# Largest source value per destination taken from the edge-count matrix, with the row gather moved beside it and into the weighted pass

## What was changed

`pass_phase` of kind "max" is no longer called. In its place stands `maximum_phase`. It takes the count matrix in 7 spans of 7 destination blocks (896 columns). For each span it goes over the 49 source blocks. ACT's queue loads the strip of 128 source rows x 896 counts into a ring of 8. For each head DVE takes the smaller of the count and the source's value, which was scaled below one beforehand (by a power of two in `shift_phase`), and keeps the running maximum in PSUM, one area of 896 columns per head. A count of at least one gives the value, a count of zero gives zero. After a span ACT copies the four areas to SBUF, PE turns them into PSUM bank 7 in pieces of four or three blocks, and DVE reduces each piece over the 128 sources while it works on the next span. At the end the maxima are scaled back.

Beside this POOL gathers the first 1152 columns (`AHEAD` = 288 quads) into `k.stage`, and SP stores them to `head_rows`. The table's store moves from `shift_phase` to ACT's queue in the new phase, between the first strip and the others. The remaining 512 columns are gathered by POOL inside the weighted pass, after the additions of the groups up to 800. SP stores these too, between its loads; its program and POOL's are now written out without a loop. The destination of the stores is the same; their source is contiguous (132 of 132 floats).

```diff
+AHEAD = 288
+LATE_GROUPS = 800
+STRIPS = 8
+MAX_BLOCKS = 7
+MAX_STRIP = MAX_BLOCKS * P
...
+    k.stage = k.big[:, STRIPS * MAX_STRIP:STRIPS * MAX_STRIP + BODY * A1].rearrange("p (m c) -> p m c", c=A1)
...
+def gather_quad(k, pool, kept, z, first):
+    if z >= first + QUARTERS:
+        pool.wait_ge(kept[z % QUARTERS], ((z - first) // QUARTERS) * 16)
+    for m in range(z * QUARTER, (z + 1) * QUARTER):
+        gather_column(k, pool, m)
...
+def store_quad(k, sp, kept, z):
+    for m in range(z * QUARTER, (z + 1) * QUARTER):
+        sp.wait_ge(k.gathered[m % BODY], k.gathered_base + (m // BODY + 1) * 16)
+    q = z % QUARTERS
+    sp.dma_start(k.head_rows_dram[:, z * QUARTER * A1:(z + 1) * QUARTER * A1].rearrange("p (m c) -> p m c", c=A1),
+                 k.stage[:, q * QUARTER:(q + 1) * QUARTER, :]).then_inc(kept[q], 16)
...
+def maximum_phase(nc, k):
...
+            pool.wait_ge(tabled, 32)
+            for z in range(AHEAD):
+                gather_quad(k, pool, kept, z, 0)
...
+            def copy_tops(c):
+                if c:
+                    act.wait_ge(turned, c * per)
+                act.wait_ge(taken, (c + 1) * NB * H1)
+                for h in range(H1):
+                    act.activation(sides[h], tops[h], ACT.Copy).then_inc(copied, 1)
+            load(0)
+            rows = k.tab_h_dram.rearrange("(b p) c -> p b c", p=P)
...
+                act.dma_start(rows[:, :, 0:C], k.h[:, :, :]).then_inc(tabled, 16)
+                act.dma_start(rows[:, :, C:A1], k.asrc[:, :, :]).then_inc(tabled, 16)
+            for m in range(1, len(steps)):
+                if m >= STRIPS:
+                    act.wait_ge(taken, (m - STRIPS + 1) * H1)
+                    if (m - STRIPS + 1) % NB == 0:
+                        copy_tops((m - STRIPS + 1) // NB - 1)
+                load(m)
...
+            for m, (c, src) in enumerate(steps):
+                dve.wait_ge(loaded[m % STRIPS], 16 * (m // STRIPS + 1))
+                strip = strips[m % STRIPS]
+                if src == 0 and c:
+                    dve.wait_ge(copied, c * H1)
+                for h in range(H1):
+                    if src == 0:
+                        ins = dve.tensor_scalar(tops[h], strip, k.small_asrc[:, src, h:h + 1], None, ALU.min)
+                    else:
+                        dve.wait_ge(taken, (m - 1) * H1 + h + 1)
+                        ins = dve.scalar_tensor_tensor(tops[h], strip, k.small_asrc[:, src, h:h + 1], tops[h],
+                                                       ALU.min, ALU.max)
+                    ins.then_inc(taken, 1)
+                if c and src % 4 == 3 and src // 4 < per:
+                    fold((c - 1) * per + src // 4)
+            for q in range(len(folds) - per, len(folds)):
+                fold(q)
...
-                with sp.Fori(1, IT) as i:
...
+                z = AHEAD
+                for y in range(T // QUARTER):
+                    while z < T // QUARTER and y >= (late_group(z) + 13) // 2 + QUARTERS:
+                        store_quad(k, sp, late_kept, z)
+                        z += 1
+                    if y >= AHEAD:
+                        sp.wait_ge(late_kept[y % QUARTERS], ((y - AHEAD) // QUARTERS + 1) * 16)
+                    if y >= QUARTERS:
+                        sp.wait_ge(matched, (y + 1) * (QUARTER // G) - GB)
+                    load_quarter(sp, y // QUARTERS, y % QUARTERS)
...
-                turns(pool, [({"gat": 6, "value": 3}[kind], add)])
...
+                for g in range(NG):
+                    add(g, g // GB, g % GB)
+                    while m < T and (m + 1 - AHEAD * QUARTER) * LATE_GROUPS <= (g + 1) * late:
+                        z = m // QUARTER
+                        if m % QUARTER == 0 and z >= AHEAD + QUARTERS:
+                            pool.wait_ge(late_kept[z % QUARTERS], (z - AHEAD) // QUARTERS * 16)
+                        gather_column(k, pool, m)
+                        m += 1
...
-                sp.dma_start(k.tab_a_dram.rearrange("(b p) c -> p b c", p=P), k.asrc[:, :, :])\
...
-        run(pass_phase, "gat_max", "dst", k.tab_h_dram, A1, "max")
+        run(maximum_phase)
```

More of the change, by code:

```diff
@@ L149, in allocate @@
     k.bias_dram = dram("bias", (P, T * H2))
-    k.tab_a_dram = dram("tab_a", (NP, H1))
     k.tab_h_dram = dram("tab_h", (NP, A1))
@@ L1378, in pass_phase, with late_group @@
     shares = k.wk[:, 256:256 + 2 * width].rearrange("p (s c) -> p s c", s=2) if pool_adds else None
+    late_kept = [k.sem(f"{n}late_kept{q}") for q in range(QUARTERS)]
+    late = T - AHEAD * QUARTER
+    def late_group(z):
+        return -(-((z + 1) * QUARTER - AHEAD * QUARTER) * LATE_GROUPS // late)
     with nc.Block() as block:
@@ L1998, in shift_phase @@
 def shift_phase(nc, k):
-    stored, to_store, room = k.sem("shift_stored"), k.sem("shift_to_store"), k.sem("shift_room")
     def src(dve, link, part):
-        link(dve, dve.tensor_reduce(part, k.asrc[:, :, :].rearrange("p b h -> p h b"), AX.X, ALU.min))
-        link(dve, dve.tensor_scalar(part, part, -1.0, None, ALU.mult))
+        by_head = k.asrc[:, :, :].rearrange("p b h -> p h b")
+        dve.tensor_reduce(part[:, H1:2 * H1], by_head, AX.X, ALU.max)
+        link(dve, dve.tensor_reduce(part[:, 0:H1], by_head, AX.X, ALU.min))
+        link(dve, dve.tensor_scalar(part[:, 0:H1], part[:, 0:H1], -1.0, None, ALU.mult))
     def use(dve, link):
@@ L2012, in use @@
         link(dve, dve.tensor_scalar(k.asrc[:, :, :], k.asrc[:, :, :], 0.0, None, ALU.max))
[L2013 to L2018, removed]
-                sp.dma_start(k.tab_a_dram.rearrange("(b p) c -> p b c", p=P), k.asrc[:, :, :])\
[L2020 to L2023, removed]
+        spread, bits, above, under = (k.tmp[:, 8 + m * H1:8 + (m + 1) * H1] for m in range(4))
+        link(dve, dve.tensor_tensor(spread, k.tmp[:, 0:H1], k.tmp[:, H1:2 * H1], ALU.add))
+        link(dve, dve.tensor_scalar(spread, spread, 1e-30, None, ALU.max))
+        link(dve, dve.tensor_scalar(bits.bitcast(I32), spread.bitcast(I32), 0x7F800000, None, ALU.bitwise_and))
+        link(dve, dve.tensor_scalar(above, bits, 2.0, None, ALU.mult))
+        link(dve, dve.reciprocal(under, above))
+        link(dve, dve.tensor_tensor(k.small_asrc, k.asrc[:, :, :], under.unsqueeze(1).to_broadcast([P, NB, H1]),
+                                    ALU.mult))
+        link(dve, copy(dve, k.top_scale, above))
+    extreme_phase(nc, k, "low", src, 2 * H1, use)
 def leaky(dve, link, out, rows, tmp):
```

73 lines of the change are left out of this document (67 added, 6 removed).

## The computation

```python
h = (x @ W).reshape(N, H, C)                    # H = 4, C = 32
a_src = jnp.einsum('nhc,hc->nh', h, att_src)
a_dst = jnp.einsum('nhc,hc->nh', h, att_dst)
e = jax.nn.leaky_relu(a_src[src] + a_dst[dst], 0.2)
m = jax.ops.segment_max(e, dst, num_segments=N)
e = jnp.exp(e - m[dst])
s = jax.ops.segment_sum(e, dst, num_segments=N)
alpha = e / (s[dst] + 1e-16)
out = jax.ops.segment_sum(h[src] * alpha[:, :, None], dst, num_segments=N)
```

## Baseline

| | us |
|---|---|
| median of 3 executions (12469.35 to 12510.95) | 12472.41 |
| the profiled execution's own time | 12476.63 |
| its span | 12474.8 |
| store of the table, from its first issue to the first gather | 5838.3 to 5875.7 |
| pass "max" to the first operation after it | 5875.7 to 7999.25 |
| weighted pass | 8010 to 9348 |

### Its profile

How to read it: one execution, slowest core, us unless ns; L and a number is a source line. 1 busy time by engine, 2 the same in 40 slices (tenths; PEclk the granted TensorE clock), 3 DMA queues, 4 the chain that set the end, 5 groups by cost and what they waited for, 6 DMA issues and landing times. The chain is left out here.

```text
span 12474.8 us, 230823 instructions
## 1 busy us (share of the span) xinstructions
PE 9053.7 (73%) x44536; PEld 6406.9 (51%) x44537; DVE 8246.8 (66%) x27123; ACT 4349.4 (35%) x13741; POOL 6822.3 (55%) x7337
## 2 busy tenths in 40 slices
PE   4888870067766459794777777799995777777498
PEld 4777760066666335452222222477774666666344
DVE  7999990078888940204777777788886776677601
ACT  0111110022222000102888888544443555555200
POOL 0777777777777730001777777433333777777200
PEclk9555555555555579897999999999997888888699
DMA  1000000157777658583444444533332333333277
GB/s 31 2 2 2 2 2 2 30 171 207 206 207 206 171 203 306 196 306 91 108 108 108 108 108 109 85 84 84 85 80 85 107 106 106 106 106 106 32 260 256
DMA packets 1388032, 1458.75 MB, mean 117 GB/s; under 512 B 259876, under 2 KB 1239808, under 8 KB 1349472
## 3 DMA queue, kind: packets, MB, share of 16 engines
q1 hardware_dynamic: 866640, 981.82, 25.1%
q0 software_dynamic: 234960, 339.86, 12.4%
q10 hardware_dynamic: 286272, 135.29, 3.7%
HBM read 1051.25 MB, written 404.95 MB: 117 GB/s over the span
## 5 line engine op out<-in xcount | busy, mean ns | idle before, releaser
L1447 POOL DMA_INDIRECT room<-tab_h,idx x1664 | 1574.5, 946 | 1731.3 <-POOLq L2486 1198.4
L1532 PE MATMUL banks<-acc,room 128*128 128x512 f32 x3328 | 1646.2, 619 | 513.9 <-ACT acc L1476 415.8
L2192 POOL DMA_INDIRECT big<-tab_kv,idx x1664 | 1597.7, 960 | 697.9 <-issue 477.0
L1476 ACT ACTIVATE acc<-ident,room 128x128 f32<-128x128 f32 x5824 | 1747.0, 387 | 435.4 <-DMA room<-tab_h,idx 414.9
L875 POOL DMA_INDIRECT by_dst<-x,h x1456 | 1549.7, 1064 | 453.2 <-issue 443.7
L875 POOL DMA_INDIRECT by_src<-big,h x1568 | 1506.0, 960 | 492.7 <-issue 477.8
L1532 PEld LDWEIGHTS banks<-acc,room 128*128 128x128 f32 x3328 | 573.7, 192 | 1585.6 <-issue 1338.6
L1579 DVE TENSOR_REDUCE room<-banks 128x4 f32<-128x1024 f32 x832 | 1018.8, 1225 | 470.3 <-PE banks L1532 454.0
L1171 DVE SCALAR_TENSOR_TENSOR acc<-acc,h,banks 128x128 f32<-128x128 f32 x3966 | 1084.5, 341 | 194.4 <-DMA cells<-acc 194.3
L1715 PE MATMUL banks<-big,h 128*128 128x448 f32 x2744 | 1036.6, 541 | 17.0 <-DMA big<-cells 17.0
L1746 DVE COPY acc<-banks 128x448 f32<-128x448 f32 x18 | 11.2, 625 | 1567.2 <-PE banks L1715 1565.6
(11 more groups left out here) (454 smaller groups left out, 17625.0 us busy)
## 6 DMA issues: line engine op xcount, KB each, us to landing
big<-cells SPq DMA_DIRECT2D x262, 1568.0 KB
cells<-acc SPq DMA_DIRECT2D x1985, 64.0 KB
cells<-acc ACTq DMA_DIRECT2D x1984, 64.0 KB
head_rows<-room SPq DMA_DIRECT2D x416, 264.0 KB, 3.2
room<-head_rows SPq DMA_DIRECT2D x416, 264.0 KB, 2.8
acc<-w_rows SPq DMA_DIRECT2D x208, 512.0 KB
room<-cells SPq DMA_DIRECT2D x32, 1568.0 KB
room<-tab_h,idx POOLq DMA_INDIRECT x1664, 3.6
```

What stands on the lines that cost most here:

```text
L1447: pool.indirect_dma_start(far[:, m % BODY, 0:row], None, table, bass.IndirectOffsetOnAxis(k.idx[:, m:m + 1], axis=0)).then_inc(k.gathered[ ...
L1476: last = act.activation(diag[:, j % MAX_RING, t, hd, :], k.ident[:, :], ACT.Copy, scale=k.gat[:, ring(j) + t, C + hd:C + hd + 1])
L1532: last = pe.matmul(k.psum[G * (j % MAX_RING) + t][:, :], oh, rhs, start=True, stop=True)
L2192: pool.indirect_dma_start(far[:, m % (G * RING), 0:2 * C], None, k.tab_kv_dram, bass.IndirectOffsetOnAxis(k.idx[:, m:m + 1], axis=0)).then ...
```

## On the chip

Run time went down by 4.0%.

The median of ten executions is 12024.6 us (11955.69 to 12030.57), beside 12536.7 for the kernel before (ten executions, 12469.35 to 12556.61, taken along with it): the ratio is 0.9595, 95% interval 0.9572 to 0.9618. The forecast was 11894. The profiled execution took 12021.72 us, with a span of 12019.9. Executions of either kernel differ by up to some 85 us, by the profiles for the most part in a stage that the change doesn't touch, where DVE waits for the writes `cells<-acc` (194.4 us of idle time in the profile of before, 254.4 in that of after, 186 to 270 over all profiles of this case), so the two passes are compared by themselves, and medians with medians.

The account below looks back on a forecast made before the run. POOL's gathers were taken to bound the pass "max". From 12476.6 us, the window's 2161 - 1574 = 587 was saved and 8 added in the weighted pass: 11898, as a median about 11894 us; range 11860 to 12030.

Parts of the forecast that it names:

- A: Weighted pass: POOL becomes its bound, register loads perhaps not running under gathers; total 11955 to 12077 us; chance 0.15.
- B: New phase: running maxima don't overlap and take 1.15 us each; +109 us, total 12003; chance 0.11.
- The bound of the old pass: Old pass "max": POOL's 1664 gathers, 1.251 us apart, set about 2106 us whatever the other engines do.
- Start, 36 us: New phase's start: 3 us of small operations, then DVE waits about 33 us for strips behind the table's stores.
- Running maxima, 1464 us: New phase: 1368 DVE operations of 896 columns at 1.07 us each, 1464 us.
- C: New phase: reading and writing the same PSUM columns halves DVE's rate; +1272 us, total 13166, slower than before; chance 0.08.
- Folds, borders, tail, 74 us: New phase: 48 folds 28 us, six span borders 24, copies, last folds and scaling at the end 22.
- What hides beside it: New phase: POOL's 1152 gathers end about 95 us before DVE; DMA engines' share 0.77, so both stay hidden.
- D: New phase: DMA engines or stores hold POOL back, gathers slower than 1.33 us; +60 us, total 11955; chance 0.05.
- E: New phase: strips' loads come late at each span border, so DVE starves; +50 us; chance 0.03.
- Gathers in the weighted pass, +8 us: Weighted pass: 512 late gathers fit in POOL's idle time; only DMA pauses at the last 33 columns add 8 us.
- A rule against this change: Weighted pass: DVE's shared-port hold costs at most 0.12 us a gather, 61 us over 512, under POOL's idle time.

Follow-up runs that it names:

- e11: Changed kernel with all 1664 columns gathered beside the maxima, none in the weighted pass; window 2140.5 us, weighted pass 1328.3 us, time 12479.04 us.
- e8: Changed kernel with 1216 columns instead of 1152 gathered beside the maxima and the table's stores on SP's queue; 11998.49 us, ratio 0.9577 to the kernel before.
- e6: Changed kernel with each POOL addition of the weighted pass waiting for one-hots of group g+6; pass 1335.7 us, time 11933.9 us, ratio 0.9531.
- e1: Changed kernel without the 512 late gathers, their stores and SP's waits for them, additions kept; weighted pass 1327.0 us.
- e3: Changed kernel without POOL's additions in the weighted pass, late gathers and stores kept; weighted pass 1255.0 us.
- e4: Changed kernel without POOL's additions in the weighted pass and without the late gathers and their stores; weighted pass 1240.3 us.
- e7: Changed kernel with the weighted pass's one-hots comparing a copy of the ramp in PSUM; weighted pass 1353.1 us.
- e2: e1 with four register loads meant in place of each late gather, but absent from the program; weighted pass 1326.1 us.
- e9: Changed kernel with 1152 columns ahead, e6's wait and e8's place for the table's stores; 11866.92 us, ratio 0.9482 to the kernel before.

## Review

### Why the prediction was right and wrong

*The time:* 12024.6 lies 5.4 us below the top of the stated range (11860 to 12030), and partly by luck. The forecast's own span ended at 11940, and the range went up to 12030 for the sake of A and B, neither of which occurred. Against it worked that the kernel before was slower in its ten executions than in the three, by 64.3 us. By difference, 578 us less were forecast and 512.1 measured.

*The bound of the old pass:* right. POOL's 1664 gathers set it; e11 shows it, with DVE's work already replaced and 21 us gained.

*Start, 36 us:* right within 5. The second strip came after 27.9 us instead of 33 (the store of the four values took 11.47 us of issue instead of 15.66).

*Running maxima, 1464 us:* right. 1.062 us each against 1.07. The two bounds from the earlier trace rows were 1.05 and 1.09, and rival B's 1.15 is the duration of one (1148 ns); they overlap by 86 ns. B fell, and C with it: a PSUM operand at both ends costs DVE nothing that shows.

*Folds, borders, tail, 74 us:* right within 10. Six borders took 3.6 us each instead of 4, the tail 18.5 instead of 22. The forecast of 1574 for the window was 28 too long, near 5 of it from the start, 11 from the maxima, 6 from borders and tail; the rest is in small steps.

*What hides beside it:* right, though the terms of its sum were off. The DMA engines stood at 0.70 (forecast 0.77), but the strips took 35.5% instead of 28, the gathers 20.5 instead of 30.8, and the stores 14.3 instead of 18.4; the stores' source is now contiguous, and 217541 packets for 111 MB became 41472 for 78 MB, which the forecast's "same pace" left out. Gathers came at 1.248, POOL's last ended 59 us ahead of DVE's last maximum and some 79 ahead of the window's end (forecast 95). D and E fell. e8 shows that this cover was as thin as said.

*"Gathers in the weighted pass, +8 us": this step failed.* The pass grew by 96.5. The step counted the gathers in POOL's time and in the DMA engines', where indeed nothing was lost: ACT waited 1.0 us for POOL, and POOL was busy for 63% of the pass, less than the 80% I expected: an addition takes 487 ns rather than 0.57 us, the pass is longer, and the 0.3 us of issue in each gather, which I had counted, are no busy time. It didn't ask what POOL's instructions do to DVE's while they run. The part "A rule against this change" looked at one direction alone, whether DVE holds up POOL's gathers, and priced it in POOL's idle time. What counts is the other: POOL's additions and gathers hold up DVE's operations from SBUF to SBUF, and DVE is near full (busy for 87% of the pass). It could have been read in the profile before: one-hots with a median of 281 ns but a mean of 310, and PE's weight loads waited 118.2 us for them in 597 small waits. That spread was in the trace, and I took the mean as the price of the operation.

The Trainium skill (SBUF — State Buffer, Who interferes with whom) states it for both engines: the pair of ports that VectorE and GpSimd share is an exclusive lock, the one that issues first has it for its whole instruction, and the other is blocked meanwhile. The same page (A bandwidth-pool intuition that's wrong) puts the end of such a block at about 115 ns after VectorE's end, for GpSimd's descriptors; that direction no run here measures. The trace agrees with the lock for the additions: long one-hots end 82 to 153 ns after them. For the gathers the measurement is milder. In the pass "max" of before, one-hots that start 0.50 to 0.65 us into a gather of 0.95 us end 0.99 to 1.00 us after its start, whenever they began, and those that start 0.1 to 0.45 us into it take the usual 278 ns. As a one-hot needs 0.28 us, they were let go some 0.71 us after the gather's start: by this estimate a gather holds them for about 0.25 us of its time, and not throughout. Where page and measurement differ here, the measurement counts.

*Rival A* gave 11955 to 12077, and the measured 12024.6 lies in it; but its mechanism didn't occur. POOL is not the bound and e6, with POOL's additions later still, is the faster. A right price from a wrong cause would have led to the wrong remedy, less work on POOL, where the right one was another order of the same work.

*Shown, argued, open.* Shown: the loss comes with the gathers (e1), comes to more than the gathers alone because of the additions (e3, e4), is in DVE's operations from SBUF to SBUF (e7), and goes for the greater part by a wait that adds no work and takes none away (e6). Argued from the times of instructions: how long a gather holds the port. Most of the runs with something left out are single executions; what speaks for their differences is that the pass repeats closely: 1326.1 to 1328.3 us in before, e1, e2 and e11, 1335.7 and 1335.8 in e6 and e9. Open: whether what they fall on is the whole reason why the same 512 gathers cost 14.7 us without additions and 64.3 with the additions moved aside. Open too: why e8 has so few of the groups that are held through gather and addition. They give 32 of the 40.8 us by which its pass shrank, more than in proportion to 64 gathers fewer.

### What to carry to other kernels

Before moving work to an engine that is idle, ask what its instructions do to the bound engine's while both run, not only whether it has time; an operation whose mean lies well above its median in the bound engine's list, with no wait of its own, may be held by another engine: look for what ends just before the long ones do. Where GpSimd and VectorE both work from SBUF to SBUF, order them: a GpSimd instruction that has slack should wait for the VectorE ones that have none, even if that makes it late (here by 0.6 us a group, for 88.8 us of the pass). And when work leaves a bound engine, count how far the next one lies behind it (here 79 us): that is all that may be given back to it.

### What the runs showed of the hardware that I had not expected

- A one-hot of 128x128 f32 takes 280 ns from SBUF, and up to 1016 ns with GpSimd's addition and gather beside it; from PSUM it takes 344 and never more than 350. The slower source is the faster kernel by 71.4 us of the pass.
- An operation of 128x8 elements is held too: 171 ns without additions, 226 with them, 212 with the gathers behind the displaced additions.
- A wait more on GpSimd made the kernel before faster as well, by 65.7 us of its pass (ratio 0.9949).
- Two-input operations of 896 columns with PSUM as input and output follow each other at 1.062 us though each lasts 1.148.
- The store of four values beside each row, 11.47 us of issue alone on its queue and 15.66 in the kernel before, takes 19.98 us when strips are loaded beside it.
